# A decoder layer on eight cores: cross attention run by pairs of units, with a split first load and a reordered feed-forward entry

## The edit

Front: the first chunk of context and key weights, one transfer before, becomes three (context columns, then the two halves of the key weights), and the rest of the context, one transfer before, becomes three, of which two are issued behind the token rows. ScalarE and VectorE split in another order, VectorE does more of the token norm ahead of the key splits, and TensorE takes the products with the high weights of a chunk for four blocks first and those with the low weights after. The warm-up has 11 products in place of 13. Middle: from unit 6 on, the scores of two units, the transposes of two units and both output halves of a group follow each other, in four periods; VectorE puts the second maximum of a pair between the two halves of a copy, except in the last period, where both copies come before it; ScalarE's steps are ordered to match. Tail: the last projection is issued whole before the transposes of the first token tile, the rounding of that tile is cut around `r_row`, and one clock-keeping product is left of two.

```diff
@@ -210,7 +210,8 @@
 
         x_in, const_in, decay_in = sem("x_in"), sem("const_in"), sem("decay_in")
         tab_in = [sem("tab_in_q"), sem("tab_in_k")]
-        c_in = [sem(f"c_in{n}") for n in range(CC + 1)]
+        c_in = [sem(f"c_in{n}") for n in range(2 * CC)]
+        k_in = [sem("k_in0"), sem("k_in1")]
         w_in = [sem(f"w_in{s}") for s in range(SLOTS + 2)]
         W_LANDED = [16 * (ROUND[n] + (SLOT[n] > 1)) for n in range(len(PIECES))]
         f_in = [sem(f"f_in{s}") for s in range(FSLOTS + len(F_HOME))]
@@ -281,11 +282,11 @@
         def lo_made(n):
 
             made = [m for m in SPLIT if m <= n and (m in LO_ON_POOL) == (n in LO_ON_POOL)]
-            return (w_lo_pool, len(made)) if n in LO_ON_POOL else (w_lo_dve, len(made) + CC)
+            return (w_lo_pool, len(made)) if n in LO_ON_POOL else (w_lo_dve, len(made) + CC + 1)
 
         def hi_made(n):
 
-            return w_hi_done, SPLIT.index(n) + 1 + CC
+            return w_hi_done, SPLIT.index(n) + 1 + CC + 1
 
         def context(n):
 
@@ -294,7 +295,7 @@
 
         def context_landed(n):
 
-            return c_in[min(n, CC)], 16
+            return c_in[n], 16
 
         def last_unit(t):
 
@@ -405,10 +406,16 @@
                 into = wq_f[:, n - FIRST["wq"], :] if PIECES[n][0] == "wq" else flat(w_raw, n)
                 sp.dma_start(into, w_split[PIECE_AT[n]:PIECE_AT[n] + size].rearrange("(p m) -> p m", p=128)).then_inc(w_in[SLOT[n]], 16)
 
-            for c in range(CC):
+            sp.dma_start(first[:, 0, 0:KW], front[:, 0, 0:KW]).then_inc(c_in[0], 16)
+            for n in range(2):
+                part = slice(KW + n * 256, KW + (n + 1) * 256)
+                sp.dma_start(first[:, 0, part], front[:, 0, part]).then_inc(k_in[n], 16)
+            for c in range(1, CC):
                 sp.dma_start(first[:, c, :], front[:, c, :]).then_inc(c_in[c], 16)
-            sp.dma_start(ctx_raw[:, :, K_HALF[1]], ctx_t).then_inc(c_in[CC], 16)
+            sp.dma_start(ctx_raw[:, 0, K_HALF[1]], ctx_t[:, 0, :]).then_inc(c_in[CC], 16)
             sp.dma_start(x_in_b[:, :, :], x_rows).then_inc(x_in, 16)
+            for c in range(1, CC):
+                sp.dma_start(ctx_raw[:, c, K_HALF[1]], ctx_t[:, c, :]).then_inc(c_in[CC + c], 16)
             sp.dma_start(idn[:, :], ident).then_inc(const_in, 16)
             load_piece(2)
             sp.dma_start(b1_c[:, :], b1).then_inc(const_in, 16)
@@ -631,6 +638,10 @@
                 act.wait_ge(w_in[SLOT[n]], W_LANDED[n])
                 act.activation(flat(w_hi, n), flat(w_raw, n), ACT.Copy).then_inc(w_hi_done, 1)
 
+            def k_weight_0(n):
+                act.wait_ge(k_in[n], 16)
+                act.activation(w_hi[:, n, 0:256], first_keys[:, 0, n, :], ACT.Copy).then_inc(w_hi_done, 1)
+
             def k_weight(c):
                 act.wait_ge(c_in[c], 16)
                 act.activation(w_hi[:, 0:2, c * 256:(c + 1) * 256], first_keys[:, c, :, :], ACT.Copy).then_inc(w_hi_done, 1)
@@ -698,8 +709,8 @@
             act.dma_start(pw_decay, decay).then_inc(decay_in, 16)
             act.wait_ge(init, 5)
             table(ACT.Silu)
-            in_order((c_split, 0), (k_weight, 0), (c_split, 1), (k_weight, 1), (c_split, 2), (k_weight, 2),
-                     (c_split, 3), (k_split, 0), (k_split, 1), (c_split, 4), (c_split, 5), (k_split, 2), (k_split, 3), (w, 2), (k_split, 4), (k_split, 5))
+            in_order((c_split, 0), (k_weight_0, 0), (k_weight_0, 1), (k_weight, 1), (c_split, 1), (k_weight, 2), (c_split, 2),
+                     (c_split, 3), (c_split, 4), (k_split, 0), (c_split, 5), (k_split, 1), (k_split, 2), (k_split, 3), (w, 2), (k_split, 4), (k_split, 5))
             x_split()
             in_order((w, 3), (k_split, 6), (w, 4), (w, 5), (k_split, 7), (w, 6), (qk_copy, 0), (w, 7), (qk_copy, 1), (w, 8),
                      (qk_copy, 2), (w, 9), (qk_copy, 3), (w, 10), (v_copy, 0), (w, 11), (v_copy, 1), (v_copy, 2), (v_copy, 3),
@@ -748,15 +759,16 @@
             y_copy(0)
             bv_copy(NST - 2)
             in_order((y_copy, 1), (f, 13), (q_split, 0), (f, 14), (exp, 0), (exp, 1), (q_split, 1), (f, 15), (exp, 2), (bv_copy, NST - 1),
-                     (exp, 3), (exp, 4), (f_sign, 0), (pt_copy, 3), (exp, 5), (o_copy, 0), (exp, 6), (f_sign, 1),
-                     (pt_copy, 5), (exp, 7), (o_copy, 1), (exp, 8), (f_sign, 2), (pt_copy, 7), (exp, 9), (o_copy, 2), (f_sign, 3), (exp, 10), (f_sign, 4),
-                     (pt_copy, 9), (exp, 11), (o_copy, 3), (exp, 12), (pt_copy, 11), (r_copy, 0), (exp, 13), (f_sign, 5),
+                     (exp, 3), (exp, 4), (f_sign, 0), (pt_copy, 3), (exp, 5), (o_copy, 0),
+                     (exp, 6), (exp, 7), (pt_copy, 5), (f_sign, 1), (o_copy, 1), (exp, 8), (exp, 9), (pt_copy, 7), (f_sign, 2), (o_copy, 2),
+                     (exp, 10), (exp, 11), (pt_copy, 9), (f_sign, 3), (o_copy, 3), (exp, 12), (exp, 13), (pt_copy, 11), (r_copy, 0), (f_sign, 4), (f_sign, 5),
                      (pt_copy, 12), (exp, 14), (f_sign, 6), (f_sign, 7), (pt_copy, 13), (o_copy, 5), (exp, 15), (x2_copy, 0), (pt_copy, 14), (pt_copy, 15), (o_copy, 6), (r_copy, 1))
             table(ACT.Gelu)
 
-            def x_quant(t):
-                act.wait_ge(f_xt_full, t + 1)
-                for part in (slice(0, KC // 2), slice(KC // 2, KC)):
+            def x_quant(t, halves=(0, 1)):
+                for half in halves:
+                    part = slice(half * KC // 2, (half + 1) * KC // 2)
+                    act.wait_ge(f_xt_full, t + 1)
                     act.activation(xq_t[:, part, t * TT:(t + 1) * TT], P[:, 6 + t, 0:KC * TT].rearrange("p (c n) -> p c n", c=KC)[:, part, :], ACT.Identity, bias=magic[:, 1:2]).then_inc(f_xt, 1)
 
             def r_column(t):
@@ -786,8 +798,9 @@
             act.activation(cr[:, 0, :], cn[:, 0, :], ACT.Identity, bias=magic[:TT, 0:1], scale=cs[:, 0, 23:24]).then_inc(f_xr_act, 1)
             r_column(0)
             f_sign(8)
-            x_quant(0)
+            x_quant(0, (0,))
             r_row(0)
+            x_quant(0, (1,))
             f_sign(9)
             gelu(0, 0)
             gelu(0, 1)
@@ -824,9 +837,13 @@
                 dve.wait_ge(*hi_made(n))
                 dve.tensor_tensor(flat(w_lo, n), flat(w_raw, n), raw(flat(w_hi, n)), ALU.subtract).then_inc(w_lo_dve, 1)
 
+            def k_weight_0(n):
+                dve.wait_ge(w_hi_done, n + 1)
+                dve.tensor_tensor(w_lo[:, n, 0:256], first_keys[:, 0, n, :], raw(w_hi[:, n, 0:256]), ALU.subtract).then_inc(w_lo_dve, 1)
+
             def k_weight(c):
                 part = slice(c * 256, (c + 1) * 256)
-                dve.wait_ge(w_hi_done, c + 1)
+                dve.wait_ge(w_hi_done, c + 2)
                 dve.tensor_tensor(w_lo[:, 0:2, part], first_keys[:, c, :, :], raw(w_hi[:, 0:2, part]), ALU.subtract).then_inc(w_lo_dve, 1)
 
             def x_split():
@@ -904,21 +921,20 @@
                     step(*at)
 
             w = w_split_lo
-            in_order((c_split, 0), (k_weight, 0), (c_split, 1), (k_weight, 1), (c_split, 2), (k_weight, 2),
-                     (c_split, 3), (k_split, 0), (k_split, 1))
+            in_order((c_split, 0), (k_weight_0, 0), (k_weight_0, 1), (c_split, 1), (k_weight, 1), (c_split, 2), (k_weight, 2), (c_split, 3))
 
             dve.wait_ge(x_in, 16)
             for t in range(NT):
                 dve.bn_stats(ln_st[:, t, :], x_in_b[:, t, :]).then_inc(ln_stats, 1)
-                c_split(CC + 1 + t)
             for t in range(NT):
                 dve.wait_ge(ln_stats, t + 1)
                 dve.sem_inc(held_dve, 1)
                 dve.bn_aggr(ln_mv[:, t, :], ln_st[:, t, :]).then_inc(ln_var, 1)
-            in_order((k_split, 2), (k_split, 3))
+            in_order((c_split, 4), (k_split, 0), (c_split, 5))
             dve.wait_ge(ln_rstd, 1)
             for t in range(NT):
                 dve.tensor_scalar(xn[:, t, :], x_in_b[:, t, :], ln_mv[:, t, 0:1], ln_rs[:, t:t + 1], ALU.subtract, ALU.mult).then_inc(xn_done, 1)
+            in_order((k_split, 1), (k_split, 2), (k_split, 3))
             in_order((w, 2), (k_split, 4), (k_split, 5))
             x_split()
 
@@ -961,8 +977,10 @@
                 dve.wait_ge(sc_full, u + 1)
                 dve.tensor_reduce(negmax[:, t, h:h + 1], score_row(u), AX.X, ALU.max, negate=True).then_inc(max_done, 1)
 
-            def pt_copy(u):
-                for half in range(1 if u in COPY_ON_ACT else 2):
+            def pt_copy(u, halves=(0, 1)):
+                for half in halves:
+                    if half == 1 and u in COPY_ON_ACT:
+                        continue
                     dve.wait_ge(pt_full, 2 * u + half + 1)
                     if u >= PT_SLOTS:
                         dve.wait_ge(*pt_free((u - PT_SLOTS) // 2))
@@ -1010,13 +1028,21 @@
             pt_copy(1)
             row_max(4)
             pt_copy(2)
-            for u in range(3, 12):
-                row_max(u + 2)
-                pt_copy(u)
-                if u == 3:
```

(61 more changed lines are left out.)

## What the kernel has to compute

```python
def _L0_attn_ref(hidden_states, w_qkv, w_gated, w_proj, decay):     # retention
    q, k, v = split(hidden_states @ w_qkv.T); q, k = _xpos(q, k)
    retention = einsum(q, k) * scale * dm;  out = einsum(retention, v)
    normed = (out - mu) / sqrt(var + EPS)
    return silu(hidden_states @ w_gated.T) * normed @ w_proj.T
def _L0_xattn_ref(x, context, Wq, Wk, Wv, Wo, bo):
    q, k, v = x @ Wq, context @ Wk, context @ Wv                     # 8 heads of 64
    sim = jnp.einsum('bihd,bjhd->bhij', q, k) * SCALE
    out = jnp.einsum('bhij,bjhd->bihd', softmax(sim), v)
    return out @ Wo + bo
def _L0_ffn_ref(x, w1, b1, w2, b2, gamma, beta):
    h = gelu(qlinear(layernorm(x, gamma, beta), w1, b1))             # 8-bit rows, ternary weights
    return qlinear(h, w2, b2)
x = x + _L0_attn_ref(_layernorm(x), ...)
x = x + _L0_xattn_ref(_layernorm(x), ctx_768, ...)
x = x + _L0_ffn_ref(_layernorm(x), ...)
```

## Baseline

| | value |
|---|---|
| profiled execution's own time | 169.39 us |
| span of the slowest core in it | 167.5 us (all cores 166.4 to 167.6) |
| median of 3 runs, lowest, highest | 190.26, 168.99, 190.39 us |
| PE busy | 159.9 us, 95% of the span |
| DVE, ACT, POOL busy | 112.7, 113.3, 73.2 us |
| PE share of the chain that ended last | 81% |
| PE idle waits named by the profile | 1.2 before the warm-up, 1.2 (first key product), 0.6, 0.6, 0.4 us |
| HBM read | 34.43 MB |

### One profiled run, no edit

One profiled execution on the slowest core, in us unless ns is written; L12 is line 12 of the kernel. 1 busy time (PEld: TensorE's weight loads), 2 busy tenths in 40 slices (PEclk: granted clock), 3 DMA queues, 4 the chain that ended last, 5 costly groups with the idle time before them and its releaser, 6 DMA issues.

```text
span 167.5 us, 3076 instructions; the slowest of 8 cores (166.4 to 167.6 us)
## 1 busy us (share of the span) xinstructions
PE 159.9 (95%) x1116; PEld 131.8 (79%) x1116; DVE 112.7 (67%) x237; ACT 113.3 (68%) x200; POOL 73.2 (44%) x78
## 2 busy tenths in 40 slices
PE   7599989999999999999999999999999999989991
PEld 7598979977899998877779987888886784656660
DVE  0348999999822599878261769766873690889831
ACT  3438497093367739799945795779869277899930
POOL 1580804973169842600011659996204107127500
PEclk9999999999999999999999999999999999999998
DMA  5899959849999999998798976999990000200003
GB/s 129 220 274 333 323 183 308 311 159 280 282 336 327 243 290 308 342 335 300 206 272 112 303 276 181 256 342 267 289 327 24 0 6 18 110 0 0 0 13 100
DMA packets 10815, 35.12 MB, mean 210 GB/s; under 512 B 1720, under 2 KB 2240, under 8 KB 10688
## 3 DMA queue, kind: packets, MB, share of 16 engines
q1 hardware_dynamic: 10768, 34.93, 68.9%
q10 hardware_dynamic: 32, 0.00, 0.0%
HBM read 34.43 MB, written 0.47 MB: 208 GB/s over the span
## 4 chain that ended last, share of the span: by engine, by line
PE 81%; ACT 7%; DVE 5%; DMA 3%; issue 1%; POOL 1%; POOLq 0%
PE psum L73 13%; PE psum L74 12%; PE psum L75 12%; PE psum L1366 7%; PE psum L1353 7%; PE psum L1332 4%; PE psum L1310 4%; PE psum L1393 4%; DMA first<-in_front 3%; PE psum L1336 3%; ACT w_q L686 3%; PE psum L1479 3%; PE psum L1221 2%; PE psum L1460 2%; PE psum L1211 2%; ACT h_g L775 2%
## 5 line engine op out<-in xcount | busy, mean ns | idle before, releaser
L632 ACT ACTIVATE w_hi<-w_raw 128x1024 fp32r<-128x1024 f32 (+1 forms) x18 | 18.4, 1036 | 9.2 <-DMA w_raw<-in_w_split 9.2
L825 DVE TENSOR_TENSOR w_lo<-w_raw,w_hi 128x1024 fp32r<-128x1024 f32 x16 | 21.1, 1335 | 1.3 <-ACT w_hi L632 1.3
L962 DVE TENSOR_REDUCE small<-psum 112x1 f32<-112x750 f32 x16 | 14.9, 938 | 7.7 <-PE psum L1336 7.7
L727 ACT ACTIVATE prob<-psum,small 112x750 f32<-112x750 f32 x16 | 14.1, 885 | 6.5 <-DVE small L962 6.4
L73 PE MATMUL psum<-xt_hi,w_hi 128*128 128x224 f32 x64 | 17.9, 279 | 0.6 <-DVE xt_lo L836 0.6
L74 PE MATMUL psum<-xt_lo,w_hi 128*128 128x224 f32 x64 | 17.6, 275 | 0.0
L75 PE MATMUL psum<-xt_hi,w_lo 128*128 128x224 f32 x64 | 17.5, 274 | 0.0
L566 POOL TENSOR_SCALAR f_raw<-f_raw,wq_inv 128x1024 f32<-128x1024 f32 x12 | 13.3, 1120 | 9.2 <-DVE o_f L996 5.2
L682 ACT ACTIVATE f_raw<-f_raw 128x1024 f32<-128x1024 f32 x16 | 16.7, 1047 | 0.1
L686 ACT ACTIVATE w_q<-f_raw,magic 128x1024 bf16<-128x1024 f32 x12 | 13.6, 1145 | 0.0
L1353 PE MATMUL psum<-idn,prob 112*125 112x112 f32 x96 | 13.2, 273 | 0.1
(11 more groups left out here) (184 smaller groups left out, 427.2 us busy)
## 6 DMA issues: line engine op xcount, KB each, us to landing
f_raw<-in_w_ffn SPq DMA_DIRECT2D x28, 512.0 KB, 9.0
w_raw<-in_w_split SPq DMA_DIRECT2D x19, 512.0 KB, 8.8
w_raw<-in_w_ffn SPq DMA_DIRECT2D x4, 512.0 KB, 7.7
tab<-in_xpos SPq DMA_DIRECT2D x2, 896.0 KB, 11.8
first<-in_front SPq DMA_DIRECT2D x3, 444.0 KB, 6.2
dmat<-pw_scr SPq DMA_DIRECT2D x1, 1127.0 KB, 10.6
wq_f<-in_w_split SPq DMA_DIRECT2D x2, 512.0 KB, 12.6
ctx_raw<-in_ctx_t SPq DMA_DIRECT2D x1, 561.0 KB, 10.1
```

What stands on the lines that cost most here:

```text
L632: act.activation(flat(w_hi, n), flat(w_raw, n), ACT.Copy).then_inc(w_hi_done, 1)
L727: act.activation(prob[:, u % PROB_SLOTS, :], score_row(u), ACT.Exp, bias=negmax[:, t, h:h + 1], accum_out=rsum[:, t, h:h + 1]).then_inc(ex ...
L825: dve.tensor_tensor(flat(w_lo, n), flat(w_raw, n), raw(flat(w_hi, n)), ALU.subtract).then_inc(w_lo_dve, 1)
L962: dve.tensor_reduce(negmax[:, t, h:h + 1], score_row(u), AX.X, ALU.max, negate=True).then_inc(max_done, 1)
```

## On the chip

Change in run time: +1.0%.

The changed kernel takes 170.93 us in the median of six runs (170.69 to 171.43). Against the kernel of before the ratio is 1.0105, with a 95% interval of 1.0076 to 1.0134: about 1.8 us slower. (The kernel of before was measured at two levels, 169 and 190 us; every ratio here is taken at the lower one, where the changed kernel was in all six runs.)

What follows compares the result with a forecast made beforehand. TensorE was taken to bound the kernel where the change acts: 169.39 - 0.5 (front) - 1.0 (middle) + 0.6 (tail) = 168.5 us, range 167.0 to 190.2 to hold both measured levels; within 2% had chance 0.90.

Steps and rivals of the forecast that it cites:

- TensorE bounds the kernel, so only its order and its waits count: Where the change acts: TensorE busy 95% of the span, without a gap through cross attention; its order and start count.
- The front gains 0.5 us net: Front: earlier first key product and token rows, against a new wait for key splits; net 0.5 us gained.
- the first key product would start up to 1 us earlier: Front: a first chunk in three smaller transfers lets the first key product, at 7.66 before, start up to 1 us earlier.
- the wait for the key splits: Front: VectorE makes token rows before three key splits, so TensorE gets a new wait of about 1 us near 17 us.
- The pairs gain 1.0 us: Middle: pairing halves the switches between kinds of product over eight units, at 0.25 us a unit; 1.0 us gained.
- The tail loses 0.6 us: Tail: projection products of 0.86 us no longer cover ScalarE's rounding; 0.6 us lost, less whatever one clock-keeping product gives back.
- Slower if the key splits hold TensorE by 2 to 3 us and the second maximum delays the exponentials: 172 us: Front and middle, strongest slower case: late key splits and a maximum waiting on a copy; 172 us, over 2% slower 0.05.

## Afterwards

### Why the prediction was wrong

The forecast was 168.5 us, a little faster than the 169.39 of the profiled run before; the kernel became 1.05% slower (170.93 us). **The main cause of the measured outcome is that the new orders make TensorE wait for other engines: +1.18 us at the front, where VectorE's splits of context and keys now stand behind its work on the token rows; +0.68 us in the last period of the pairs, where a unit's transposes go to a PSUM bank that the unit just before has filled; and +0.53 us at the feed-forward entry, where the projection no longer covers ScalarE's rounding. Against this stand 0.75 us from an earlier start on the token rows, nearly all of it the split transfers' (0.72 us with only the transfers put back), and 0.40 us won by the pairing.** The sum is +1.24 us in the median of the cores; the slowest core moved by 1.49, because the arrival of data differs from core to core.

1. *TensorE bounds the kernel, so only its order and its waits count.* Right. From the first product of the q projection to the scores of unit 6 the two kernels run the same steps in 83.9 us; what the front loses there arrives later undiminished.

2. *The front gains 0.5 us net.* This step failed: the first q product came 0.42 us later (22.17 against 21.75, medians of the cores). That the first key product would start up to 1 us earlier was about right: 1.1 us in the median, 2.1 us between the two slowest cores. The reason given was not: with one transfer for the first chunk, but the new orders, it started at 5.90 us against 5.74 with three. And it is not on the path that ends the front. That path runs from VectorE's first step on the token rows (their statistic). On every core of the kernel before, the first q product came 7.97 us after it; on every core after, 9.15 (to 0.02). Core 3 had its statistic at 14.13 us in both traces, so its VectorE timelines can be read side by side. Before:

```profile
14.13 0.68 DVE L912 BATCH_NORM_STATS2 small<-x_in_b 112x6 f32<-112x512 f32 x1
14.73 0.53 DVE L821 TENSOR_TENSOR c_lo<-ctx_raw,c_hi 128x374 fp32r<-128x374 f32 x1
...
16.39 0.97 DVE L841 TENSOR_TENSOR k_lo<-psum,k_e 128x376 fp32r<-128x376 f32 x2
17.77 1.08 DVE L921 TENSOR_SCALAR xn<-x_in_b,small 112x512 f32<-112x512 f32 x2 [0.40 <-POOL small L510]
...
20.82 1.14 DVE L836 TENSOR_TENSOR xt_lo<-psum,xt_hi 128x448 fp32r<-128x448 f32 x2
```

   After:

```profile
14.13 1.29 DVE L928 BATCH_NORM_STATS2 small<-x_in_b 112x6 f32<-112x512 f32 x2 [1.17 <-DMA x_in_b<-in_x]
...
15.67 0.52 DVE L834 TENSOR_TENSOR c_lo<-ctx_raw,c_hi 128x374 fp32r<-128x374 f32 x1
...
17.13 1.08 DVE L936 TENSOR_SCALAR xn<-x_in_b,small 112x512 f32<-112x512 f32 x2
18.13 1.45 DVE L858 TENSOR_TENSOR k_lo<-psum,k_e 128x376 fp32r<-128x376 f32 x3
...
21.99 1.16 DVE L853 TENSOR_TENSOR xt_lo<-psum,xt_hi 128x448 fp32r<-128x448 f32 x2 [0.37 <-ACT xt_hi L652]
```

   The token rows are normalised 0.64 us earlier (17.13 against 17.77), and nobody can use it: TensorE has to finish block 6 of the eight key blocks first, that block needs the bank which the split of block 2 frees, and this split now stands behind the token rows (18.13 and later). One more step stands later: the split of a context piece (`c_lo`, 15.67 instead of 14.73), for which TensorE's product starts at 16.24 instead of 15.32. TensorE's transposes of the tokens start at 20.83 instead of 19.04, and `xt_lo` 1.17 us later. The prediction did see the wait for the key splits ("about 1 us near 17 us", measured 0.61 us at 19.18), but set it against the early start of the keys, which had already been lost, and put the later split of the context at nothing (0.55 us of waiting at 16.24). Runs of single edits settle it. With the two key splits moved ahead of the token rows the delay fell from 9.15 to 8.50 us. The 0.53 us that stay are read from the times as the later split of the context; that was not tested by itself. With the transfers of before under the new orders it stayed at 9.15 and the q products came at 22.89 us, the latest of all. With the whole front put back it was 7.97 and the kernel 1.0047 of before.

3. *The pairs gain 1.0 us.* This step failed twice. The gain of the pairing was mis-sized: a period of two units went from 4.48 to 4.35 us, 0.13 us and not the 0.25 that 1.0 us over four periods means. The estimate took scores and transposes to gain as the output products do. The output products give 0.15 us (1.45 to 1.30) and the scores 0.1 (1.56 to 1.46), but the twelve transposes in a row lose 0.11: they take 1.58 us and not the 1.47 of two groups of six. Their fourth half has to have its bank back from VectorE's copy of the first, and there is a gap. The table of stretches after (stretch, length, then busy time of PE, PEld, DVE, ACT, POOL, clock, DMA share and GB/s):

```profile
108.65:109.58 0.93, 0.93 (x11) 0.93 (x9) 0.88 (x3) 0.45 (x1) 0.85 (x2) 1.00 1.01 255
109.58:109.70 0.12, 0.12 (x2) 0.00 (x0) 0.12 (x2) 0.12 (x1) 0.12 (x1) 1.00 0.75 307
109.70:110.20 0.50, 0.50 (x4) 0.40 (x3) 0.50 (x1) 0.40 (x2) 0.50 (x2) 1.00 1.00 287
```

   The weight loads (PEld, the second busy time) stop for 0.12 us while PE still counts as busy, and VectorE's copy ends at 109.65 (109.14 and 0.51). The Trainium skill, in "Perfetto Trace Analysis", section "Identifying the Most-Contended Engine", says to judge how near TensorE is to its peak by the rate of useful matmul work and the busy share of weight loads, and not by the busy share of matmuls, as these are pipelined. The trace agrees that the two shares part: in this stretch it has 0.00 us of weight loads against 0.12 of matmuls. That this gap is the copy's is read from the times and was not tested.

   The second failure was a wait that nobody had priced. The last period took 5.54 us instead of 4.86, because unit 11's transposes go to the bank that unit 10's second half has just filled. In the kernel before, the scores of another unit stood between them. The prediction looked at the load of VectorE and ScalarE against the period and not at the banks. With the second maximum put ahead of that second copy the period grew by another 0.85 us, which shows that the copy is what TensorE waits for, although the profile named the exponential. The pairs alone in the kernel before lengthened the stretch by 0.29 us (18.30 to 18.59).

4. *The tail loses 0.6 us.* Right in cause and close in size: 0.53 us. From the second tile's projection to the first hidden product of the first tile it is 4.70 us instead of 4.01, and the one clock-keeping product less gives 0.16 back. With the tail alone put back, the stretch was 10.17 us again and the kernel 1.0032 of before.

5. *Slower if the key splits hold TensorE by 2 to 3 us and the second maximum delays the exponentials: 172 us.* The first half is what happened, at under half the size (0.61 us of waiting for the key splits, 1.18 us of lag in all). The second did not: in the first period the pair's second exponential ended at 111.42 us, and TensorE's transposes of that pair began at 112.98.

### What to carry to other kernels

Find the event from which a stage's end keeps a constant distance on all cores. Here it was VectorE's first step on the token rows, 7.97 us ahead of the first q product on eight of eight cores. The key products' start, 1.1 us earlier in the median, did not shorten that distance, and the steps that were moved behind the token rows lengthened it by 1.18 us. When two units of work are set side by side, list for each PSUM bank who filled it last and how many steps stand between: grouping saves 0.13 us a period here, and one reuse of a bank in the very next step costs 0.68. And look at what a product hides before moving it: 0.86 us of projection had covered ScalarE's rounding.

### What the runs showed of the hardware that was not expected

A wait of 1.6 us can cost more than its own length. With the second maximum put ahead of the last copy in the fourth period, TensorE waited 1.6 us on every core. On five cores the period took 6.4 us; on the other three the granted clock then fell to 0.50, the 1.2 GHz level, and the period took 7.35 to 8.00 us. The table of stretches for one of the three (the clock is the third number from the right; TensorE waits in the first stretch):

```profile
122.00:123.00 1.00, 0.19 (x2) 0.01 (x1) 1.00 (x2) 0.84 (x2) 0.00 (x0) 1.00 1.02 262
...
125.00:126.00 1.00, 1.00 (x8) 0.72 (x8) 0.00 (x0) 0.70 (x2) 0.00 (x0) 0.50 0.51 197
```

The first transfer lands fast, and those queued behind it take longer. On the slowest core after, the 188 KB of context columns landed 2.5 us after issue, the next two of 128 KB in 4.2 us (median) and the two of 444 KB in 7.0 us, against 6.1 us for the three of 444 KB in the profile of before (core 7). The view of DMA issues after (KB each, median us to landing):

```profile
first<-in_front SPq DMA_DIRECT2D x2, 444.0 KB, 7.0
...
first<-in_front SPq DMA_DIRECT2D x2, 128.0 KB, 4.2
...
first<-in_front SPq DMA_DIRECT2D x1, 188.0 KB, 2.5
```

The Trainium skill, in "DMA: Bandwidth & Descriptors", section "Anatomy of one DMA — SWDGE (gpsimd) path", puts one transfer that GpSimd issues at about 2.0 us plus its bytes at 436 GB/s; the transfers here are issued by SyncE. By that rule the estimate for 188 KB is 2.4 us, and the trace agrees for the first transfer (2.4 to 2.6 us on the eight cores); for those queued behind it the measured times stand far above it. Cutting the first chunk in three brought the second chunk back by about 1 us (ScalarE's first step on it started at 8.25 us instead of 7.25 before, medians of the cores; with the transfers of before and all the new orders it was 7.1). The first product it brought forward by 0.2 us only, as the comparison of 5.90 with 5.74 us above shows.
